# A recurrent layer that is alone in its slot: its columns halved over two groups of PSUM rows

**Profile.** One profiled execution on the slowest core, in us unless ns is written; L12 is line 12 of the kernel. 1 busy time (PEld: TensorE's weight loads), 2 busy tenths in 40 slices (PEclk: granted clock), 3 DMA queues, 4 the chain that ended last, 5 costly groups with the idle time before them and its releaser, 6 DMA issues.

```text
span 770.8 us, 12477 instructions
## 1 busy us (share of the span) xinstructions
PE 719.1 (93%) x3998; PEld 482.9 (63%) x3998; DVE 588.9 (76%) x965; ACT 456.4 (59%) x1025; POOL 420.1 (55%) x452
## 2 busy tenths in 40 slices
PE   5798899999999999999999999999999999888885
PEld 2365576667676767676666767676767666555442
DVE  1369988888979798888888897979888888773211
ACT  2444456666656565766666666757576666654562
POOL 0107875665656666566666565756665666553001
PEclk9999999999999999999999999999999999999999
DMA  8423110111202021211111110202121101000000
GB/s 318 172 83 116 34 35 21 29 28 30 54 21 56 22 55 28 55 28 35 36 41 42 42 42 22 55 22 56 28 57 28 42 22 34 14 14 2 14 14 14
DMA packets 21328, 35.93 MB, mean 47 GB/s; under 512 B 3472, under 2 KB 11152, under 8 KB 20624
## 3 DMA queue, kind: packets, MB, share of 16 engines
q1 hardware_dynamic: 21264, 35.14, 16.7%
HBM read 14.16 MB, written 4.19 MB: 24 GB/s over the span
## 4 chain that ended last, share of the span: by engine, by line
PE 76%; ACT 9%; DVE 8%; issue 5%; DMA 2%; SPq 0%; POOL 0%; DVEq 0%; ACTq 0%; POOLq 0%
PE ps_lstm L789 15%; PE ps_k L810 8%; PE ps_k L812 7%; PE ps_k L811 7%; PE ps_rnn L759 6%; PE ps_rnn L766 5%; PE ps_o L810 4%; PE ps_o L811 4%; PE ps_o L812 4%; PE ps_q L811 3%; PE ps_q L810 3%; PE ps_q L812 3%; PE ps_att L852 3%; PE ps_hid L778 3%; ACT gate_x L389 2%
## 5 line engine op out<-in xcount | busy, mean ns | idle before, releaser
L294 POOL TENSOR_TENSOR att<-relay_weight,relay_d 128x512 f32<-128x512 f32 x64 | 68.2, 1066 | 120.7 <-DVE relay_weight L615 113.0
L789 PE MATMUL ps_lstm<-lstm_wh,h 128*64 128x512 f32 x512 | 129.1, 599 | 4.6 <-ACT h L416 3.1
L648 DVE TENSOR_TENSOR weighing<-ps_q,key 128x1536 f32<-128x1536 f32 (+1 forms) x84 | 113.4, 1370 | 8.7 <-DMA key<-key 6.0
L299 POOL TENSOR_TENSOR weighing<-weighing 128x512 f32<-128x512 f32 x64 | 86.0, 1343 | 57.4 <-DVE weighing L627 57.4
L627 DVE TENSOR_TENSOR weighing<-ps_w,key 128x1536 f32<-128x1536 f32 (+1 forms) x84 | 113.4, 1369 | 1.1
L655 DVE TENSOR_REDUCE score<-weighing 128x24 f32<-128x1536 f32 x64 | 112.2, 1753 | 2.2
L389 ACT ACTIVATE gate_x<-ps_k 64x512 f32<-64x512 f32 x128 | 76.0, 593 | 63.2 <-PE ps_k L812 62.4
L344 ACT ACTIVATE rows<-ps_rnn 128x256 f32<-128x256 f32 (+1 forms) x80 | 30.4, 380 | 103.9 <-PE ps_rnn L766 103.6
L759 PE MATMUL ps_rnn<-rnn_w,X 128*64 128x256 f32 x512 | 89.1, 398 | 0.5 <-ACT ps_rnn L352 0.5
L304 POOL TENSOR_TENSOR att<-weighing 128x512 f32<-128x512 f32 x64 | 83.7, 1308 | 9.5 <-POOL weighing L301 0.4
L766 PE MATMUL ps_rnn<-rnn_w,hid 128*64 128x256 f32 x512 | 83.6, 381 | 0.0
(11 more groups left out here) (109 smaller groups left out, 1677.4 us busy)
## 6 DMA issues: line engine op xcount, KB each, us to landing
key<-key SPq DMA_DIRECT2D x128, 128.0 KB, 2.2
out<-X SPq DMA_DIRECT2D x16, 256.0 KB, 2.5
X<-x_in SPq DMA_DIRECT2D x10, 256.0 KB, 3.0
rnn_w<-rnn_in SPq DMA_DIRECT2D x2, 512.0 KB, 5.7
key<-wk_in SPq DMA_DIRECT2D x1, 1024.0 KB, 6.9
weighing<-wq_in SPq DMA_DIRECT2D x1, 1024.0 KB, 9.9
lstm_wh<-wv_in SPq DMA_DIRECT2D x1, 1024.0 KB, 13.0
X<-x_in SPq DMA_DIRECT2D x1, 1024.0 KB, 15.1
```

Source lines behind the costliest of these rows:

```text
L299: nc.gpsimd.tensor_tensor(mix[:, 0], mix[:, 0], mix[:, 1], ALU.add).then_inc(mix_pair, 1)
L648: last = nc.vector.tensor_tensor(prod[:, j:j + n], ps_q[:].unsqueeze(1).broadcast_to([P, n, HALF]), key[:, h, a:a + n], ALU.mult)
L789: last = nc.tensor.matmul(ps_lstm[half * N:(half + 1) * N], h2[:, k], lstm_wh[:, k, half], start=False, stop=(k == KT - 1), skip_group_che ...
```

**Starting point.**

| | before |
|---|---|
| median of 3 runs | 772.96 us (771.83 to 775.9) |
| the profiled execution | 772.58 us, span 770.8 us |
| TensorE / VectorE / ScalarE / GpSimd busy | 93% / 76% / 59% / 55% |
| 20 to 160 us (slots 2 to about 17): TensorE, VectorE busy | 125.86, 110.75 of 140 us |
| 150 to 655 us: TensorE, VectorE busy | 499.93, 436.58 of 505 us |
| 655 to 771 us (the tail): TensorE, VectorE, ScalarE busy | 92.80, 47.88, 59.78 of 116 us |
| chain that ended last, whole span | PE 76%, ACT 9%, DVE 8%, issue 5% |
| `ps_rnn` in that chain | L759 6%, L766 5% |
| one weight load of `ps_rnn` (64 columns), L766 | 0.138 us |
| tanh L344, seed L352, copy L399 (us each) | 0.38, 0.39, 0.27 |

**Reference program.**

```python
def step(prev_h, xw):                 # layers 0 and 3, xw = x_t @ Wx + b
    next_h = jnp.tanh(prev_h @ Wh + xw)
    return (next_h, next_h)
...
x = x + _L0_cond_ref(x, cond_1024, L0_cond_Wx, L0_cond_Wh, L0_cond_b)
x = x + _L1_cond_ref(x, cond_1024, ...)   # attention, 16 heads of 64
x = x + _L2_cond_ref(x, cond_1024, ...)   # LSTM
x = x + _L3_cond_ref(x, cond_1024, L3_cond_Wx, L3_cond_Wh, L3_cond_b)
```

**Modification.** In a slot with only one plain layer, `ps_rnn` is used as 128 rows by 128 columns. Columns 0 to 127 of the layer's result go to rows 0 to 63, columns 128 to 255 to rows 64 to 127. Each product is given as two products of half the width, with the same stationary operand. Seed and tanh then cover 128 columns, one transpose turns all of it, and the copy into `hid` reads its two halves. The seed needs a bias laid out the same way, `rnn_half_bias`, loaded in the place of `rnn_bias`, which is loaded later. Slots with both layers issue what they did.

```diff
-        def active(slot):
+        def alone(slot):
+
 
             which = [l for l, _ in layers(slot)]
-            return slice(which[0] * N, (which[-1] + 1) * N)
+            return which[0] if len(which) == 1 else None
+
+        def parts(slot):
+
+            l = alone(slot)
+            if l is None:
+                return [(l, t, slice(l * N, (l + 1) * N), slice(0, D), slice(0, D)) for l, t in layers(slot)]
+            t = layers(slot)[0][1]
+            return [(l, t, slice(m * N, (m + 1) * N), slice(0, P), slice(m * P, (m + 1) * P)) for m in range(KT)]
+
+        def width(slot):
+            return D if alone(slot) is None else P
...
-            sp.dma_start(rnn_bias[:], rnn_bias_in).then_inc(ld_bias, 16)
+            sp.dma_start(rnn_half_bias[:], rnn_half_bias_in).then_inc(ld_half_bias, 16)
...
             sp.dma_start(gate_bias[:], gate_bias_in).then_inc(ld_gate_bias, 16)
+            sp.dma_start(rnn_bias[:], rnn_bias_in).then_inc(ld_bias, 16)
...
                 act.wait_ge(rnn_mm, slot + 1)
-                r = active(slot)
-                nc.scalar.activation(rows[r], ps_rnn[r, 0:D], ACT.Tanh).then_inc(rnn_tanh, 1)
+                w = width(slot)
+                nc.scalar.activation(rows[:, 0:w], ps_rnn[:, 0:w], ACT.Tanh).then_inc(rnn_tanh, 1)
 
             def seed_rnn(slot):
 
                 if slot == 0:
                     act.wait_ge(primed, 1)
+                    act.wait_ge(ld_half_bias, 16)
+                if slot == RNN3:
                     act.wait_ge(ld_bias, 16)
                 wait(act, rnn_tanh, slot)
-                nc.scalar.activation(ps_rnn[:, 0:D], rnn_bias[:], ACT.Copy).then_inc(rnn_seeded, 1)
+                l = alone(slot)
+                b = rnn_bias[:] if l is None else rnn_half_bias[:, l]
+                nc.scalar.activation(ps_rnn[:, 0:width(slot)], b, ACT.Copy).then_inc(rnn_seeded, 1)
...
                 wait(act, x4_done, slot - 1 - RNN3)
-                r = active(slot)
-                turned_rows = ps_hid[:, 0:2 * P].rearrange("p (m r) -> p m r", m=KT)
-                nc.scalar.activation(hid[:, slot % 2, :, r], turned_rows[:, :, r], ACT.Copy).then_inc(hid_done, 1)
+                l = alone(slot)
+                r = slice(0, 2 * N) if l is None else slice(l * N, (l + 1) * N)
+                turned_rows = ps_hid[:, 0:KT * P] if l is None else ps_hid[:, 0:P]
+                nc.scalar.activation(hid[:, slot % 2, :, r], turned_rows.rearrange("p (m r) -> p m r", m=KT),
+                                     ACT.Copy).then_inc(hid_done, 1)
...
                 for k in range(KT):
-                    for layer, t in layers(slot):
-                        nc.tensor.matmul(ps_rnn[layer * N:(layer + 1) * N, 0:D], X[:, k, columns(t)],
-                                         rnn_w[layer][:, 0, k], start=False, stop=False, skip_group_check=True)
+                    for layer, t, r, cols, w in parts(slot):
+                        nc.tensor.matmul(ps_rnn[r, cols], X[:, k, columns(t)], rnn_w[layer][:, 0, k, w],
+                                         start=False, stop=False, skip_group_check=True)
 
             def rnn_step(slot):
                 wait(pe, hid_done, slot)
                 for k in range(KT):
-                    for layer, _ in layers(slot):
-                        last = nc.tensor.matmul(ps_rnn[layer * N:(layer + 1) * N, 0:D],
-                                                hid[:, (slot + 1) % 2, k, layer * N:(layer + 1) * N],
-                                                rnn_w[layer][:, 1, k], start=False, stop=(k == KT - 1),
+                    for layer, _, r, cols, w in parts(slot):
+                        last = nc.tensor.matmul(ps_rnn[r, cols], hid[:, (slot + 1) % 2, k, layer * N:(layer + 1) * N],
+                                                rnn_w[layer][:, 1, k, w], start=False, stop=(k == KT - 1),
                                                 skip_group_check=True)
                 last.then_inc(rnn_mm, 1)
...
                 wait(pe, h2_done, min(slot - LSTM, T))
-                for m in range(KT):
+                for m in range(width(slot) // P):
                     last = nc.tensor.matmul(ps_hid[:, m * P:(m + 1) * P], rows[:, m * P:(m + 1) * P], identity[:],
                                             start=True, stop=True, is_transpose=True, skip_group_check=True)
                 last.then_inc(rnn_turned, 1)
...
         "rnn_bias_in": over_rows(np.stack([np.asarray(L0_cond_b), np.asarray(L3_cond_b)]), N),
+        "rnn_half_bias_in": np.stack([over_rows(np.asarray(b).reshape(KT, P), N) for b in (L0_cond_b, L3_cond_b)], axis=1),
```

More of the change, by code:

```diff
@@ L34, with sequence_stack_kernel @@
 SLOTS = T + RNN3
-def sequence_stack_kernel(nc, x_in, cond_in, cond2_in, gate_bias_in, rnn_bias_in, q_bias_in, k_bias_in, v_bias_in, out_bias_in,
+def sequence_stack_kernel(nc, x_in, cond_in, cond2_in, gate_bias_in, rnn_bias_in, rnn_half_bias_in, q_bias_in, k_bias_in, v_bias_in, out_bias_in,
                           identity_in, rnn0_in, rnn3_in, lstm_x_in, lstm_h_in, wq_in, wk_in, wv_in, wo_in, out):
@@ L66, in sequence_stack_kernel @@
         rnn_bias = sb("rnn_bias", [D])
+        rnn_half_bias = sb("rnn_half_bias", [2, P])
         q_bias = sb("q_bias", [2, HALF])
@@ L129, in sequence_stack_kernel @@
         ld_wo, ld_ob, ld_lstm, ld_rnn3 = (sem(f"ld_{n}") for n in ("wo", "ob", "lstm", "rnn3"))
-        ld_wx = sem("ld_wx")
+        ld_wx, ld_half_bias = sem("ld_wx"), sem("ld_half_bias")
         X_LOADS = [(0, 2), (2, 8), (8, 24)] + [(a, a + CHUNK) for a in range(XRING, T, CHUNK)]
```

**Forecast.** Where a plain layer runs alone, TensorE's in-order matmuls were taken as the path, priced by the columns each group streams. 10 us from slots 0 to 15 plus 8 us from the tail made 18 us: 755 us, range 745 to 764.

**Effect.** Faster: a run takes 1.6% less time than it did.

| | before | after |
|---|---|---|
| median | 773.44 us (771.83 to 775.9, 4 runs) | 760.71 us (758.01 to 763.05, 4 runs) |
| ratio, 95% interval | | 0.9841 [0.9814, 0.9868] |
| profiled execution, its span | 772.58, 770.8 us | 758.01, 756.1 us |
| granted TensorE clock over the span | 0.993 | 0.983 |

What follows compares the result with a forecast made beforehand.

Steps and rivals of the forecast that it cites:

- The step on the products' price: Slots with a lone plain layer: halved columns cut an instruction from 0.22 to about 0.11 us, 0.8 us off a slot.
- The way to a slower kernel: Narrow products go at weight-load pace, 0.14 us each: 16 take 2.24 us against 1.95; 778 us; slower given 0.03.
- The step on the tail: Slots 64 to 79: nothing in every second slot while gates are projected, 0.4 to 0.8 us in others, last 0.9 to 1.1; 8 us.
- the 0.55 us that TensorE was said to idle for `h`: Tail, every second slot while gates are projected: TensorE already idle 0.55 us behind ScalarE's copy of h, so no gain there.
- The step on the head: Slots 0 to 15: of 1.1 us a slot, 0.65 us counted because VectorE is busy too; 10 us over 16 slots.

**Why the prediction was right, and by how much it missed.**

The forecast was 755 us from 773, 10 us from slots 0 to 15 and 8 us from slots 64 to 79; measured were 760.71 us, 12.7 us less than before. Direction and range held, and so did the mechanism, two groups of rows that stream side by side. The sum was 5.3 us too large: the gain of slots 0 to 15 was over-counted, for the wrong reason in part, and the granted clock was left out.

**The main cause of the gain.** A lone plain layer's products are spread over both groups of PSUM rows, which stream side by side, so each streams 128 columns and not 256. Groups of products that started 0.91 us apart start 0.49 us apart, twice a slot, in 32 slots. That the groups are what counts was shown by giving the kernel before the same twice-as-many, half-as-wide products on one group of rows: 0.93 us, and 772.39 us in all, ratio 0.9984 [0.9962, 1.0007]: no gain. With the half-wide products alone on both groups, and seed, tanh and transposes as wide as before, the ratio was 0.9899 [0.9871, 0.9928]; the rest of the gain, down to 0.9841 [0.9814, 0.9868], comes from the smaller tanh (0.38 to 0.27 us), the smaller seed (0.39 to 0.28 us) and one transpose in place of two.

The Trainium skill (TensorE: Matmul & The Clock Gate, Part 3: Packing small matmuls — row/col tiling) says that matmuls on different tiles of the array overlap, and gives a measured 2.38 times for three column tiles. This case's traces agree: with two groups the same work goes 0.93 / 0.49 = 1.9 times as fast as on one.

**The step on the products' price** (0.8 us a slot, the pitch of 128-column transposes): right. Twice 0.42 us is 0.84 us. The way to a slower kernel, weight loads one after another at 0.14 us, did not come about: eight loads and eight products fit in 0.49 us.

**The step on the tail** (nothing in every second slot behind ScalarE's copy of `h`, 0.4 to 0.8 us in the others, 0.9 to 1.1 in the last, 8 us in all): right in kind, 7.2 us in the profiled execution between the tanhs of slots 63 and 79. The lead grew by 0.6 to 1.3 us in nine of the 16 slots, by 0.2 to 0.4 us in two, and stood still or shrank by up to 0.7 us in five. TensorE's wait for `h` grew from 3.1 to 7.7 us. The last slot shrank from 2.84 to 1.82 us, the full 1.0 us; the three ahead of it gave 0.4 to 0.8 us. One reading was off: the 0.55 us that TensorE was said to idle for `h` already are the idle time of a weight load; the products before and behind it were less than 0.1 us apart, and no product waited over 0.2 us for `h` in the kernel before. The conclusion held all the same, since `h` came only just in time.

**The step on the head** (0.65 us a slot over 16 slots, 10 us, held back by VectorE, which was said to be nine tenths busy from 58 us on): too large. The lead at slot 16 was 7.1 us in the profiled execution, of which 2.3 us were there at the first tanh and partly chance. Slots 1 to 16 gave 4.9 us, 0.30 us a slot. In a kernel with unused products (fillers) in TensorE's waits, which hold the clock up, they gave 5.9 us, so the larger part of this miss is not the clock. Nor did the shortfall lie where the forecast put it. VectorE was at nine tenths only from 58 to 96 us and at eight tenths behind that, and slots 8 to 12, which run about there, gave 2.7 us, 0.55 us a slot. Slots 4 to 7 gave 0.2 us; there the clock was at 0.92, and with fillers they gave 1.1 us. Slots 13 to 16 gave 0.35 us at full clock, and no more with fillers. In the chain of work that leads up to 140 us, TensorE's share of the stretch from 100 us on fell from 37.0 to 25.5 us, while ScalarE's rose from 2.6 to 5.3, VectorE's from none to 5.2 and that of transfers from none to 2.2: other engines came last where TensorE had. From 60 to 100 us TensorE's share fell from 10.3 to 1.7 us and GpSimd's rose from none to 8.1. This is read from the traces; no run tested it.

**What the forecast left out: the clock.** It did not speak of the granted clock, and so priced every slot at the full one. With less to do, TensorE idles more and falls to the 1.2 GHz level more often: over the span the granted clock went from 0.993 to 0.983, from 30 to 60 us from 1.00 to 0.92. Filling its waits with unused products about as long as the waits or shorter brought the clock to 0.995 and the time to 756.25 us (755.7 to 756.8), ratio 0.9794 [0.9763, 0.9825]. So the clock takes back some of what the change earns. How much depends on the count: 4.5 us by the two medians, 3.6 us by the ratios, 2.4 us by each kernel's gain on the kernel before that ran beside it; the two intervals just overlap. Two to five times as many fillers, at the same clock of 0.995, made it 770.56 us: they stood on the path. That time goes with the clock is seen without any filler too: of 25 executions of the kernel before in one set, the 12 with a granted clock of 0.993 took 770.1 to 773.2 us, the 7 with 0.984 to 0.987 took 774.5 to 777.1 us. What the lower level costs a slot is seen in the kernel whose halves were only in slots 64 to 79: with TensorE at 1.2 GHz in part of it (granted clock 0.74 over the slot), slot 77 took 7.02 us, against 5.42 us at full clock and 6.26 us in the wide layout at full clock.

The Trainium skill (TensorE: Matmul & The Clock Gate, What's actually happening) says that the throttled state is the default and that activity releases it. The traces agree: work that nobody reads raised the clock from 0.983 to 0.995.

Of the 5.3 us missed, then, 2.4 to 4.5 are the clock that was left out, and the rest is mostly the head, counted too large. In the two profiled executions alone, where the changed kernel's was the fastest of its four, 3.5 us are missing: 2.9 in the head, 0.8 in the tail, less 0.1 gained between.

**What to carry to other kernels.**

When an output has 64 rows and its group of PSUM rows is alone, try half of its columns on the other group: here the products went from 0.91 to 0.49 us, and tanh, seed and transposes on the full 128 rows shrank with them. Count it by the slots in which TensorE is what the next step waits for, and look in each for the wait that takes its place. And when TensorE is given less to do in a stretch that already has waits, read the granted clock there before and after: part of the gain can go to the lower level, and the run times scatter with it.

**What the runs showed that was not expected.**

- Adding work made the kernel faster and steadier: 756.25 us with a spread of 1.1 us over four runs, against 760.71 us with 5.0 us. Two to five times as many fillers in the same waits made it 770.56 us, 10 us slower than with none.
- At the 1.2 GHz level the half-wide layout runs as the wide one does at 2.4 GHz: eight instructions, 0.91 us to the next group. A stretch that ran at full clock before and falls to it now loses the whole gain. At the same level the half-wide layout keeps its lead: the wide one took 1.76 us there.
- Splitting a wide product into two narrow ones on the same rows was nearly free: 0.93 us against 0.91 for a group, in spite of twice the weight loads.
